# Splitting the DCA scores around a score step and moving the DCA softmax into the attention loop

### Which function is being tuned?

```python
def _attn(q, k, v):
    s = jnp.einsum('bhqd,bhkd->bhqk', q, k) * SCALE
    p = jax.nn.softmax(s, axis=-1)
    return jnp.einsum('bhqk,bhkd->bhqd', p, v)
...
y_dca = y[:, -DCA:, :]          # DCA = 16, H = 16, HD = 32
y_main = y[:, :-DCA, :]
...
ctx = _attn(qT, k.transpose(0, 2, 1, 3), v.transpose(0, 2, 1, 3))
...
ctx_dca = _attn(qT, k_dca.transpose(0, 2, 1, 3), v_dca.transpose(0, 2, 1, 3))
...
ctx = ctx + DCA_WEIGHT * ctx_dca
return ctx @ Wo + bo
```

### What was edited?

The DCA scores are made in two halves, one ahead of the third step's scores and one behind them. Two unused products instead of three stand behind each part but the last (six in all instead of nine). The DCA maxima and the subtraction go from ahead of the loop to the end of step 0 on DVE, the exponentials to the end of step 1 on ScalarE, the sums from step 0 to step 2, and the scaling, turn and copies from step 2 (scaling from step 1) to step 4 (scaling to step 3). DVE inverts the second step's sums ahead of the third step's maxima instead of behind them.

```diff
-DCA_TURN = 2
+DCA_MAX, DCA_SUM, DCA_TURN = 0, 2, 4
...
                 exps(0)
                 exps(1)
-                act.wait_ge(sd_used.sem, sd_used.at(b, 1))
-                act.activation(Pd, Pd, ACT.Exp).then_inc(pd_exp.sem, 1)
                 exps(2)
...
                     if it + 3 < NIT:
                         exps(it + 3)
+                    if it == DCA_MAX + 1:
+                        act.wait_ge(sd_used.sem, sd_used.at(b, 1))
+                        act.activation(Pd, Pd, ACT.Exp).then_inc(pd_exp.sem, 1)
...
-                def scores_dca():
+                def scores_dca(tokens):
                     pe.wait_ge(qk_final.sem, qk_final.at(b, 8))
                     pe.wait_ge(kbd_ready.sem, kbd_ready.at(b, 1))
-                    for t in range(LT):
+                    for t in tokens:
                         for tile in range(KT):
...
                         if t < LT - 1:
-                            dense(3, 4)
-                    i.then_inc(sd_ready.sem, 1)
+                            dense(2, 4)
+                        if t == LT - 1:
+                            i.then_inc(sd_ready.sem, 1)
...
                 scores(1)
-                scores_dca()
+                scores_dca((0, 1))
                 scores(2)
+                scores_dca((2, 3))
...
                 maxima(0)
                 maxima(1)
-                maxima_dca()
                 over_sums(0)
+                over_sums(1)
                 maxima(2)
-                over_sums(1)
                 for it in range(NIT):
...
-                    if it == 0:
+                    if it == DCA_SUM:
                         over_sums_dca()
...
                     dve.tensor_copy(PT[:, it % 6, 0], ps[:, 4, :]).then_inc(pt_d.sem, 1)
+                    if it == DCA_MAX:
+                        maxima_dca()
```

### Where does the old version spend its time?

The page is one execution under the profiler, slowest core; times in us unless marked ns, Lnnn a source line. Parts: engine busy times, 40 slices in busy tenths (PEclk is TensorE's granted clock), DMA queues, the critical chain, the costliest instruction groups (busy, mean ns, idle before and its releaser), DMA issues.

```text
span 2289.1 us, 35010 instructions
## 1 busy us (share of the span) xinstructions
PE 1862.4 (81%) x9819; PEld 1170.9 (51%) x9840; DVE 1605.4 (70%) x1950; ACT 1199.4 (52%) x2085; POOL 1125.7 (49%) x588
## 2 busy tenths in 40 slices
PE   3796897897896997995978998984888888888783
PEld 1343564343553433562434556433777777777673
DVE  7996466995567995557994556514877777877783
ACT  1553364552464453554543542004787787877783
POOL 5460261560351650551630540675777777776663
PEclk8798699898698898797988897997999999999997
DMA  5000000000000000000000005113676676776546
GB/s 209 0 0 1 10 1 1 0 0 1 10 1 1 1 0 12 1 1 1 0 0 1 1 1 202 38 51 89 153 164 127 155 170 143 158 154 151 123 52 109
DMA packets 52523, 131.37 MB, mean 57 GB/s; under 512 B 11258, under 2 KB 11706, under 8 KB 51270
## 3 DMA queue, kind: packets, MB, share of 16 engines
q0 software_dynamic: 32048, 62.79, 15.7%
q1 hardware_dynamic: 20374, 67.28, 8.7%
HBM read 203.33 MB, written 51.08 MB: 111 GB/s over the span
## 4 chain that ended last, share of the span: by engine, by line
PE 17%; issue 9%; DVE 7%; SPq 7%; POOL 4%; ACT 3%; DVEq 2%; DMA 2%; ACTq 1%; POOLq 0%
PE ps L1154 7%; POOL listd L535 4%; ACT wgup L757 2%; PE ps L1015 2%; DVE arena L1360 2%; DVE arena L1357 2%; DVEq L1651 1%; PE ps L988 1%; DMA region<-in_w_gu 1%; SPq L433 1%; SPq L424 1%; SPq L435 1%; SPq L425 1%; SPq L434 1%; SPq L426 1%
## 5 line engine op out<-in xcount | busy, mean ns | idle before, releaser
L523 POOL TENSOR_TENSOR arena<-arena,prob_scale 128x992 f32<-128x992 f32 x128 | 235.0, 1840 | 490.9 <-DVE prob_scale L1482 490.9
L517 POOL TENSOR_TENSOR arena<-arena,Cr 128x2048 f32<-128x2048 f32 (+1 forms) x60 | 263.3, 4389 | 302.0 <-DVE arena L1360 299.3
L555 POOL DMA_INDIRECT out<-region,meta x127 | 289.1, 2276 | 164.0 <-ACT region L789 114.5
L1652 DVE TENSOR_TENSOR wgup<-region,wgup 128x1536 fp32r<-128x1536 f32 x127 | 223.2, 1758 | 129.9 <-issue 97.3
L1154 PE MATMUL ps<-wgup,GTp 128*128 128x384 f32 x1524 | 307.1, 350 | 2.0 <-DVE GTp L1642 2.0
L1154 PE MATMUL ps<-wdnp,aTp 96*128 96x512 f32 x762 | 216.5, 421 | 109.7 <-DVE aTp L1666 109.6
L1154 PEld LDWEIGHTS ps<-wgup,GTp 128*128 128x128 f32 x1524 | 268.4, 194 | 4.3 <-DVE GTp L1642 2.7
L902 PE MATMUL ps<-arena,ident 128*128 128x512 f32 x512 | 241.1, 614 | 8.0 <-DVE arena L1374 6.3
L1469 DVE TENSOR_REDUCE nm<-ps 128x2 f32<-128x992 f32 x128 | 151.7, 1188 | 105.4 <-PE ps L988 105.3
L757 ACT ACTIVATE wgup<-region 128x1536 fp32r x127 | 189.4, 1491 | 68.0 <-issue 30.3
L547 POOL DMA_INDIRECT region<-Hd,meta x127 | 200.8, 1581 | 42.5 <-issue 38.4
(11 more groups left out here) (276 smaller groups left out, 3290.2 us busy)
## 6 DMA issues: line engine op xcount, KB each, us to landing
region<-in_w_gu SPq DMA_DIRECT2D x127, 768.0 KB
region<-in_w_dn SPq DMA_DIRECT2D x127, 384.0 KB
out<-region SPq DMA_DIRECT2D x1, 4352.0 KB, 15.5
Hd<-arena SPq DMA_DIRECT2D x16, 256.0 KB, 6.8
out<-X SPq DMA_DIRECT2D x16, 256.0 KB, 2.0
out<-out POOLq DMA_DIRECT2D x1, 4096.0 KB, 22.7
X<-in_x SPq DMA_DIRECT2D x1, 3072.0 KB
ctx<-in_ctxT SPq DMA_DIRECT2D x4, 512.0 KB, 3.6
```

The lines of the kernel that those rows point to most:

```text
L517: pool.tensor_tensor(hs[n % 3][:, :e], hs[n % 3][:, :e], Cr[:, n % 2, :].unsqueeze(1).to_broadcast([P, e, L]), ALU.mult).then_inc(hc_ready ...
L523: pool.tensor_tensor(Pr[s][:, :, 0:MAIN], Pr[s][:, :, 0:MAIN], escale[:, s, :].unsqueeze(2).to_broadcast([P, 2, MAIN]), ALU.mult)\
L555: pool.indirect_dma_start((out, out2)[s % 2], bass.IndirectOffsetOnAxis(meta[:, s, 0:1].bitcast(U32), 0), Yb[:, s % 4], None, compute_op=A ...
L1652: dve.tensor_tensor(wgup[:, u % 2, 1], wgu[:, ds1(at)].rearrange("p a k f -> p (a k) f"), wgup[:, u % 2, 0], ALU.subtract).then_inc(wgu_lo, 1)
```

### What were the times without the change?

| what | before |
|---|---|
| median of 3 runs | 2289.2 us |
| the profiled execution's own time | 2290.85 us |
| its span | 2289.1 us |
| PE, DVE, ACT, POOL busy | 81%, 70%, 52%, 49% |
| mean granted TensorE clock | 0.898 |
| DVE idle before the DCA maxima, 4 batches | 32.3 us |
| granted clock 249 to 282 us, first batch | 0.50 |
| granted clock 285 to 300 us, first batch | 1.00 |

### What was predicted before the run?

TensorE was taken to set the pace in attention's first stretch, except while awaiting the first normalised probabilities. 2.6 + 1.3 - 2.0 - 0.9 = 1.0 us a batch, 4 us in all, plus 4 us of clock gave 2281 us, range 2262 to 2292.

### Did it help?

The changed kernel takes 2324.6 us (median of 20 runs, 2313.65 to 2332.11); beside it the kernel before took 2295.65 us (20 runs, 2278.38 to 2314.06). The profiled execution of the changed kernel took 2323.53 us, with a span of 2321.8 us and a mean granted TensorE clock of 0.880, against 0.898 before.

The account below looks back on a forecast made before the run.

Parts of the forecast that it names:

- The idle time ahead of the first turn (2.6 us) goes: Attention's first batch, between the fourth step's scores and first turn: GpSimd scales earlier, removing 2.60 us of TensorE idle time.
- Three unused products fewer (1.3 us): On TensorE at half clock: three unused products removed, about 0.43 us each, saving 1.3 us a batch.
- divided scores (2.0 us more): Third and fourth steps' scores stand apart: together they took 2.04 us, a pair alone takes 2.02, so 2.0 us more.
- a new wait of 0.9 us ahead of the weighing: Directly ahead of the first weighing: the DCA turn's copies (0.7 us) and the handover become a wait of about 0.9 us.
- The DCA turn's new place: DCA turn directly ahead of the first weighing, which needs its copies: counted only as a wait of about 0.9 us.
- The clock may stay up in the third and fourth batch: Without the idle gap after the DCA scores: up to 6 us in each of two batches, a third counted, 4 us.
- The way to the other side: With two unused products the clock does not return in batches three and four, and the new wait is paid: 2292 us.

### Why was the prediction wrong?

It forecast 2281 us, 4 us of schedule and 4 us of clock gained from the 2289.2 us known then, with a range of 2262 to 2292 us. The kernel took 2324.6 us, against 2295.65 us before in the larger number of runs: 29 us lost where 8 us of gain were forecast.

- **The main cause.** The change moved the DCA turn from step 2 to step 4, directly ahead of the first weighing, and TensorE's clock, at 0.50 there, no longer comes back behind the first weighing but only behind the second (295.5 us instead of 285 us in the first batch), in all four batches. From the first weighing to the fourth the same products, without any idle time, take 90.47 us in the four batches instead of 71.20 us: 19.3 us of the 32.7 us between the two profiled executions. With the turn moved alone, all else as before, the clock is as late in all four batches, and the kernel took 2329.05 us (ratio 1.0119). With the two waits around the turn filled with two unused products each, the changed kernel took 2293.61 us, no slower than the kernel before (ratio 0.9983, 0.9958 to 1.0008), and in the profiled execution, the fastest of its runs, its clock was back in time in all four batches.

- **What in the move does it is not shown.** The wait of 0.94 us ahead of the weighing is new, and the one of 0.83 us ahead of the turn was there before, 9.6 us ahead of the weighing. But with products only behind the turn, and again with products only behind the first weighing, the profiled execution had the clock late in three batches and in time in one, with the same waits ahead of the weighing in all four. And the kernel before with two unused products instead of three lost more (2359.31 us, ratio 1.0249) without any idle time directly ahead of the first weighing. The moment at which the weighing comes is a rival that no run tested.

- **The idle time ahead of the first turn (2.6 us) goes.** Right: GpSimd scales the first step from 249.69 instead of 260.86, and the first turn follows the scores without a wait. The prediction said that TensorE runs on from there without a gap worth naming; it had overlooked the 0.83 us ahead of the DCA turn.

- **Three unused products fewer (1.3 us), divided scores (2.0 us more), a new wait of 0.9 us ahead of the weighing.** Right in size: a score pair alone takes 2.02 us and the wait is 0.94 us. Together they bring the first weighing from 35.25 to 34.57 us behind the first DCA product in the first batch, a gain of 0.7 us where 1.0 us was forecast (0.3 us in the second batch).

- **The DCA turn's new place was priced as a wait of 0.9 us.** This is the step that failed. The prediction said that the clock rises some 2.4 us after the first weighing begins, and took that rise as fixed to the weighing, whatever stands ahead of it. It was seen in four batches of one order of the work. With the turn directly ahead, the rise came a weighing later, some 10 us later at half clock, and that cost 19.3 us in the four batches, 4.8 us each, a term that the sum did not have.

- **The clock may stay up in the third and fourth batch, 4 us by chance.** Wrong in direction. Where the clock had come back for a while during the DCA scores, it stayed at 0.50 from there to behind the second weighing, and these two batches lost most: from the first DCA product to the fourth weighing 49.89 to 57.18 us and 50.31 to 57.16 us. Their first weighing comes 2.7 and 1.8 us later. The divided scores go with this, and the unused products do not: with three of them instead of two the divided scores still ran at 0.50 in all four batches, and the kernel took 2323.36 us, while the kernel before with two still had the short return in two of its batches.

- **The way to the other side** was named as a clock that does not return in batches three and four, for 2292 us. This did happen, though not by the two unused products, and it is the small part: the 2.7 and 1.8 us just named. It left out the return at the first weighing, on which all four batches depend.

The busy share alone tells nothing of this: in the changed kernel PE was busy without a gap from 247.86 to 278.7 us, and the granted clock stayed at 0.50. The Trainium skill, "TensorE: Matmul & The Clock Gate", section "Part 1: The HAM clock gate (the "warmup" mystery)", says that the clock is set by how busy PE has recently been and is full after a short sustained busy stretch. The rows agree in that a stretch with waits comes before a low clock (in the kernel before PE was busy for 1.34 of 3.00 us from 243 us on, and the clock was 0.50 from 249 us on). They differ in that 31 us of busy scores, unused products and transposes in a row did not bring it back. Here the measurement decides.

### What carries over to other kernels?

Where TensorE's clock is low and about to return, price a move in its order by what the clock may do and not only by the wait that it adds. Here one turn moved directly ahead of the first weighing, with a new wait of 0.94 us, cost 1.2% of the kernel. If such a place can't be avoided, a few unused products in the gaps are worth a try: here four of them a batch gave the loss back. That is no rule: four of them directly behind the first weighing gave back less (2310.88 us, ratio 1.0049), and in the kernel before, three a batch taken out from between the DCA scores cost 2.5%. Where the clock's return is seen in a few batches of one order only, do not take it for granted in another.

### What did the runs show of the hardware that was not expected?

- TensorE can be busy without a pause and stay at 1.2 GHz: with two unused products instead of three between the DCA scores of the kernel before, one batch ran from 281.99 to 333.49 us at a granted clock of 0.50 with TensorE busy in all of its 51.5 us, and the kernel took 2359.31 us, 2.5% more.
- The clock can come back ahead of any weighing: with unused products on both sides of the DCA turn, it was at 1.00 within about 1.3 us of the start of the first two (274.94), in the profiled execution. Whether these products did it, or the moment, is not shown.
- The same kernel lands differently from one execution to the next: with the products only behind the DCA turn it took from 2292.1 to 2327.2 us, and within one profiled execution three batches had the late clock and one the early one, with the same products and the same waits ahead of the first weighing.
